# Output projections into the banks of their attention units, a ring of four PSUM banks for fills, and the expert gates multiplied over 128 rows

## The diff under test

- The output projection of unit n is written to the unit's own bank instead of bank 4 (in all but the last step). The waits on its addition to the result move: the next step's value and score matmuls wait for the banks instead of every projection.
- The ring of fills gets bank 4 as its fourth bank, and the LoRA product of the output weights (P) becomes one of its fills.
- PE_STEP is reordered: Q2 ahead of T0, T1 ahead of G0, Q4 ahead of X0, T2 ahead of W0, and W1 directly behind W0, with V2 behind both. The lists of the other engines stay.
- In the prologue two small results change banks.
- The gate matmul contracts over all 128 rows of the one-hot tile and of the gates' tile instead of the 17 that hold data; the one-hot tile is zero in the other rows.

```diff
...
-PE_STEP = [("S", 0), ("Q", 0), ("Q", 1), ("V", 0), ("T", 0), ("Q", 2), ("G", 0), ("T", 1),
-           ("Q", 3), ("O", 0), ("O", 1), ("S", 1), ("V", 1), ("P", 0), ("X", 0), ("Q", 4),
-           ("X", 1), ("G", 1), ("Q", 5), ("W", 0), ("T", 2), ("V", 2), ("W", 1), ("T", 3),
+PE_STEP = [("S", 0), ("Q", 0), ("Q", 1), ("V", 0), ("Q", 2), ("T", 0), ("T", 1), ("G", 0),
+           ("Q", 3), ("O", 0), ("O", 1), ("S", 1), ("V", 1), ("P", 0), ("Q", 4), ("X", 0),
+           ("X", 1), ("G", 1), ("Q", 5), ("T", 2), ("W", 0), ("W", 1), ("V", 2), ("T", 3),
            ("Q", 6), ("O", 2), ("O", 3), ("G", 2), ("Q", 7), ("X", 2), ("X", 3), ("V", 3),
...
-FILL_KINDS = "QVG"
+FILL_KINDS = "QVGP"
 FILL_AT = {e: j for j, e in enumerate(e for e in PE_STEP if e[0] in FILL_KINDS)}
...
          + [("Q", 0), ("Q", 1), ("V", 0), ("Q", 2), ("Q", 3), ("V", 1), ("Q", 4), ("Q", 5), ("V", 2),
-            ("Q", 6), ("Q", 7), ("V", 3), ("G1", 0), ("G1", 1), ("G1", 2)])
-RING = 3
+            ("Q", 6), ("Q", 7), ("V", 3), ("P", 0), ("G1", 0), ("G1", 1), ("G1", 2)])
+RING = 4
 FILLS_AHEAD = len(AHEAD)
...
         small = sb("small", [128, 488])
-        gate_t = w_hi[0:GK, :, 1, 0:512]
+        gate_rows = w_hi[:, :, 1, 0:512]
+        gate_t = gate_rows[0:GK]
         g_hi = w_hi[:, 0, 1, 512:512 + NB * E]
...
         UNIT_BANK = bank[0:4]
-        W_BANK = bank[4]
-        RING_BANK = bank[5:8]
+        RING_BANK = bank[5], bank[6], bank[7], bank[4]
...
         def w_bank(n, last):
-            return bank[4 + n % 2] if last else W_BANK
+            return bank[4 + n % 2] if last else UNIT_BANK[n]
...
         LG_BANK = bank[0]
-        H_BANK = bank[2], bank[3], bank[0], bank[4]
+        H_BANK = bank[4], bank[2], bank[0], bank[3]
...
         filled = sem("filled")
-        fill_kept = [sem("fill_kept0"), sem("fill_kept1"), sem("fill_kept2")]
+        fill_kept = [sem("fill_kept0"), sem("fill_kept1"), sem("fill_kept2"),
+                     sem("fill_kept3")]
         rotated = sem("rotated")
...
         w_hi_done, w_lo_done = sem("w_hi_done"), sem("w_lo_done")
-        wo_lora, wo_folded = sem("wo_lora"), sem("wo_folded")
         wo_gated, wo_hi_done, wo_lo_done = sem("wo_gated"), sem("wo_hi_done"), sem("wo_lo_done")
...
-        def gate_wo(eng, count, slot):
-
-            eng.wait_ge(wo_folded, count)
+        def gate_wo(eng, of, count, slot):
+
+            eng.wait_ge(of[1], of[3])
             eng.tensor_tensor(out=wo_raw[:, slot], in0=wo_raw[:, slot],
...
                     if kind == "PG":
-                        gate_wo(pool, p + 2, 1 - slot)
+                        gate_wo(pool, fill(p, at["P", 0]), p + 2, 1 - slot)
                     if kind == "PL":
...
-            def fold_wo(count, loaded, slot):
+            def fold_wo(of, loaded, slot):
                 dve.wait_ge(ld_wo[slot], loaded)
-                dve.wait_ge(wo_lora, count)
+                dve.wait_ge(filled, of[4])
                 view = wo_raw[:, slot]
-                dve.scalar_tensor_tensor(out=view, in0=W_BANK[:, :].rearrange("p (h n) -> p h n", h=2),
+                dve.scalar_tensor_tensor(out=view, in0=of[0].rearrange("p (h n) -> p h n", h=2),
                                          scalar=LORA_SCALE, in1=view, op0=ALU.mult, op1=ALU.add) \
-                    .then_inc(wo_folded, 1)
+                    .then_inc(of[1], 1)
...
             dve.wait_ge(mod_ready, 2)
-            dve.tensor_copy(mod_c[:, 0], bank[4][:, 0:KD])
-            dve.tensor_scalar(out=mod_c[:, 1], in0=bank[4][:, KD:2 * KD], scalar1=1.0, scalar2=None,
+            dve.tensor_copy(mod_c[:, 0], bank[3][:, 0:KD])
+            dve.tensor_scalar(out=mod_c[:, 1], in0=bank[3][:, KD:2 * KD], scalar1=1.0, scalar2=None,
                               op0=ALU.add).then_inc(cols_kept, 1)
...
                 turn(ahead("Q", n), n // 2, n)
-            fold_wo(1, 16, 0)
+            fold_wo(ahead("P", 0), 16, 0)
             for m in range(3):
                 fold(ahead("G1", m), 16, 1, m)
-            gate_wo(dve, 1, 0)
+            gate_wo(dve, ahead("P", 0), 1, 0)
             for m in range(3):
...
                     if kind == "P":
-                        fold_wo(p + 2, half * 16 + (16 + 16 * slot), 1 - slot)
+                        fold_wo(fill(p, at["P", 0]), half * 16 + (16 + 16 * slot), 1 - slot)
                     if kind == "G":
...
-            def lora_wo(loaded):
+            def lora_wo(of, loaded):
...
                 pe.wait_ge(lora_lo, loaded)
+                pe.wait_ge(of[1], of[2])
                 for h in range(2):
-                    last = pe.matmul(W_BANK[:, h * 256:h * 256 + 256],
+                    last = pe.matmul(of[0][:, h * 256:h * 256 + 256],
                                      lora_p[:, 768 + h * 128:768 + h * 128 + 128],
                                      lora_c[:, 768:1024], start=True, stop=True)
-                last.then_inc(wo_lora, 1)
+                last.then_inc(filled, 1)
...
                 for k in range(KD):
-                    last = pe.matmul(bank[4][:, j:j + 1], wm_sb[:, k, col:col + 128],
+                    last = pe.matmul(bank[3][:, j:j + 1], wm_sb[:, k, col:col + 128],
                                      sil_c[:, k:k + 1], start=k == 0, stop=k == KD - 1)
...
                     values(of, 0, n)
+                if kind == "P":
+                    lora_wo(of, 2)
                 if kind == "G1":
-                    if n == 0:
-                        lora_wo(2)
                     if n < 2:
...
                             pe.wait_ge(rotated, p * 8 + (8 + 4 * n))
+                            pe.wait_ge(w_added, p * 4 - 1 + 2 * n)
                         for b in range(4):
...
                                 pe.wait_ge(rotated, p * 8 + 12)
+                                pe.wait_ge(w_added, p * 4 + 1)
                             pe.wait_ge(v_moved[slot], half * 32 + 32)
...
                         pe.wait_ge(ol_kept, p * 4 + (2 * group + 6))
-                        pe.wait_ge(w_added, unit + 1 if at else unit)
+                        if not at:
+                            pe.wait_ge(w_added, unit)
                         if n == 3 and at:
                             pe.wait_ge(rotated, p * 8 + 16)
-                        if n == 0 and at:
-                            pe.wait_ge(wo_folded, p + 2)
+                            pe.wait_ge(w_added, p * 4 + 3)
                         for i in range(2):
...
                     if kind == "P":
-                        pe.wait_ge(w_added, p * 4 + 1)
-                        lora_wo(p + 3)
+                        lora_wo(of, p + 3)
                     if kind == "Z":
...
-                return pe.matmul(bank[6 + slot][:, :], w_hi[0:GK, slot, 0, 512:UPW],
-                                 gate_t[:, half], start=True, stop=True)
+
+                return pe.matmul(bank[6 + slot][:, :], w_hi[:, slot, 0, 512:UPW],
+                                 gate_rows[:, half], start=True, stop=True)
```

## The program it belongs to

```python
# 1024 tokens, width 256, 16 heads of 128, window 64, LoRA rank 16, 8 experts of 176
mod = (_silu(c) @ wmod).reshape(1, 6, 1, 256)           # sa, ca, ga, sb, cb, gb
h1 = _layernorm(x) * (1 + ca) + sa
h = h1 * rsqrt(mean(h1 * h1) + EPS) * norm_w
Q, K, V = (h @ W.T + h @ A.T @ B.T / 16 for each)       # then split into heads
Q, K = rope(Q), rope(K)
attn = softmax(Q @ K.T / sqrt(128) + mask)              # key in (query - 64, query]
out = (attn @ V) @ wo.T + (attn @ V) @ oA.T @ oB.T / 16
x = x + ga * (h1 + out)
h = _layernorm(x) * (1 + cb) + sb
topk_w, topk_idx = top_k(softmax(h @ gate_w.T), 2)      # weights normalised to sum 1
y = sum over the two experts of topk_w * (silu(h @ w1) * (h @ w3)) @ w2
x = x + gb * (y + (silu(h @ sw1) * (h @ sw3)) @ sw2)
```

## The kernel as it stood

| what | value |
|---|---|
| time, median of 3 runs | 515.48 us (514.93 to 515.60) |
| the profiled execution: time, span | 515.61 us, 513.8 us |
| busy: TensorE matmul, weight load | 457.6 us (89%), 388.5 us (76%) |
| busy: VectorE, ScalarE, GpSimd | 292.8 us (57%), 255.6 us (50%), 229.3 us (45%) |
| TensorE's share of the chain that ended last | 77% |
| mean granted TensorE clock | 0.96 of full speed |

### Its profile

How to read it: one execution, slowest core, us unless ns; L and a number is a source line. 1 busy time by engine, 2 the same in 40 slices (tenths; PEclk the granted TensorE clock), 3 DMA queues, 4 the chain that set the end, 5 groups by cost and what they waited for, 6 DMA issues and landing times.

```text
span 513.8 us, 10335 instructions
## 1 busy us (share of the span) xinstructions
PE 457.6 (89%) x3807; PEld 388.5 (76%) x3809; DVE 292.8 (57%) x520; ACT 255.6 (50%) x696; POOL 229.3 (45%) x176
## 2 busy tenths in 40 slices
PE   1869599999999999999999999776899999999995
PEld 0658488788788788888888888665787787787784
DVE  2995956476575566565665665535474444554444
ACT  3630546466566466565465464364555454444441
POOL 2315895444445454454454443101234554554531
PEclk9978899999999999999999999997779999999999
DMA  8910500510510500600600300700023333243311
GB/s 254 316 31 1 163 29 1 121 72 1 139 50 0 151 38 0 174 15 0 188 1 0 78 1 2 221 2 26 1 72 87 93 107 87 92 108 86 93 51 41
DMA packets 17160, 38.45 MB, mean 75 GB/s; under 512 B 2352, under 2 KB 8624, under 8 KB 16624
## 3 DMA queue, kind: packets, MB, share of 16 engines
q1 hardware_dynamic: 16880, 37.73, 25.5%
q10 hardware_dynamic: 256, 0.39, 0.3%
HBM read 29.21 MB, written 1.05 MB: 59 GB/s over the span
## 4 chain that ended last, share of the span: by engine, by line
PE 77%; DVE 13%; ACT 4%; issue 3%; DMA 2%; DVEq 0%; SPq 0%; POOL 0%; ACTq 0%; POOLq 0%
PE bank L1050 50%; PE bank L1290 8%; PE bank L1206 5%; PE bank L1182 5%; DVE o_lo L908 3%; PE bank L1193 3%; PE bank L1275 2%; DMA lora_raw<-in_lora_pairs 2%; ACT probs L620 1%; DVE w_lo L256 1%; DVE res L915 1%; DVE rot_b L781 1%; PE bank L1218 1%; PE bank L1068 1%; DVE rot_a L781 1%
## 5 line engine op out<-in xcount | busy, mean ns | idle before, releaser
L1050 PE MATMUL bank<-hi_t,w_hi 128*128 128x512 f32 x240 | 101.9, 424 | 10.4 <-DVE w_lo L256 5.7
L1050 PE MATMUL bank<-lo_t,w_hi 128*128 128x512 f32 x240 | 97.7, 407 | 0.0
L1050 PE MATMUL bank<-hi_t,w_lo 128*128 128x512 f32 x240 | 97.4, 406 | 0.0
L462 POOL TENSOR_TENSOR w_lo<-w_raw,w_hi 128x640 fp32r<-128x640 f32 x28 | 44.2, 1579 | 82.8 <-ACT w_hi L599 82.6
L620 ACT ACTIVATE probs<-probs,neg_max 128x128 f32<-128x128 f32 x128 | 49.6, 390 | 46.7 <-DVE neg_max L899 46.7
L1050 PEld LDWEIGHTS bank<-hi_t,w_hi 128*128 128x128 f32 x240 | 47.4, 198 | 20.2 <-issue 10.6
L1050 PEld LDWEIGHTS bank<-hi_t,w_lo 128*128 128x128 f32 x240 | 47.3, 197 | 10.9
L1050 PE MATMUL bank<-wo_hi,o_hi 128*128 128x256 f32 x128 | 39.1, 306 | 16.3 <-DVE o_lo L908 7.2
L1050 PEld LDWEIGHTS bank<-lo_t,w_hi 128*128 128x128 f32 x240 | 47.6, 198 | 7.2
L915 DVE TENSOR_TENSOR res<-bank,res 128x512 f32<-128x512 f32 x32 | 22.1, 692 | 49.0 <-PE bank L1050 48.8
L399 POOL TENSOR_TENSOR q_t<-rot_a 128x512 f32<-128x512 f32 x16 | 20.7, 1292 | 58.8 <-DVE rot_a L783 57.8
(11 more groups left out here) (152 smaller groups left out, 1226.5 us busy)
## 6 DMA issues: line engine op xcount, KB each, us to landing
w_raw<-in_w_up SPq DMA_DIRECT2D x28, 320.0 KB, 3.0
w_raw<-in_w_qkv SPq DMA_DIRECT2D x8, 768.0 KB, 6.2
v_off<-v_sb SPq DMA_DIRECT2D x8, 512.0 KB, 5.9
v_off<-v_sb SPq DMA_DIRECT2D x8, 448.0 KB, 4.0
wo_raw<-in_w_down SPq DMA_DIRECT2D x28, 128.0 KB, 2.0
lora_raw<-in_lora_pairs SPq DMA_DIRECT2D x9, 384.0 KB, 4.9
wo_raw<-in_w_o SPq DMA_DIRECT2D x8, 256.0 KB, 6.0
x_sb<-in_x SPq DMA_DIRECT2D x1, 1024.0 KB, 7.8
```

Source lines behind the costliest of these rows:

```text
L462: pool.tensor_tensor(out=w_lo[:, s % 2, 0, 0:UPW], in0=raw_up(s), in1=w_hi[:, s % 2, 0, 0:UPW].bitcast(f32), op=ALU.subtract) \
L1050: last = pe.matmul(dst, lhs(a, at), rhs(b, at), start=n == 1, stop=n == 3 * len(contraction), **more)
```

## Timing with the edit

New time over old: 0.947, so faster.

| | before | after |
|---|---|---|
| time, median | 515.54 us (4 runs, 514.93 to 515.83) | 488.11 us (4 runs, 486.66 to 489.67) |
| ratio, 95% interval | | 0.947 [0.9437, 0.9502] |
| the profiled execution: time, span | 515.61 us, 513.8 us | 486.66 us, 484.9 us |

The two profiled executions lie 28.9 us apart. Cut at three instructions that both traces have (the second scores of the first attention step, the scores of the last step, the first gate matmul), the windows of after say where it ends up. Columns: start:end, length, busy time (count) of PE, PEld, DVE, ACT and POOL, granted clock, DMA share, GB/s.

A forecast was written before the change was run, and what follows sets the result against it. The prediction took TensorE to bound both long stages, attention steps and experts. From 515.5 us it subtracted 11 us for the steps and 9 us for the gates, giving 495.5 us, range 489 to 505.

The forecast's parts named there:

- the price of the waits in the attention steps: Attention steps: removing TensorE's visible idle times saves 1.55 us a step over 7 steps, 11 us.
- The wait for the shared bank: Before a step's last output projection: 0.97 us idle while VectorE empties the one shared bank; a bank per unit removes it.
- The wait of the first projection: Before a step's first output projection: 0.5 us of the 0.62 us idle goes, as four transposes move into the gap.
- transposes that stand together: Attention steps: transposes that now stand together save about 0.1 us more a step.
- The gates: Expert stage: 0.97 us around each 17-row gate falls to 0.58; 0.39 us times 25 gates give 9.7 us, counted as 9.
- an odd number of rows: Expert stage: the gate's odd row count supposed to cause its 0.39 us gap, as 96-row matmuls without such a gap suggest.
- The ring of four: Ring of fills: the fourth bank was said to fill no visible idle time, so nothing was counted for it.
- The feared path to a slower kernel: Attention steps: late probability transposes delay value matmuls 2 us a step (14 us), gates gain nothing; about 518 us; slower 0.04.

## Afterwards

### Why the prediction was right in direction and too small

It forecast 495.5 us (11 us from the attention steps, 9 us from the gates, nothing from the ring of four banks), and 488.11 us were measured. The main cause of the gain is that TensorE, which bounds both long stages, lost its waits in the attention steps (14.25 us between the two profiles) and the gaps around the gates (8.88 us). The step that failed is the price of the waits in the attention steps. The forecast read them from the idle column and came to 1.55 us a step (0.97 for the last projection, 0.5 for the first, 0.1 for transposes); the runs showed 1.22 us for the last and 0.87 us for the first, 2.09 us a step. A second term, the ring of four banks, was put at nothing, although TensorE waited 1.93 us for a bank in the prologue.

In the timeline of TensorE before, these matmuls stand ahead of and behind the first matmul of a step's last projection, which starts at 135.45 us (start, duration, instruction):

```profile
134.20 0.28 PE L1050 MATMUL bank<-wo_hi,o_lo 128*128 128x256 f32 x1
...
135.67 0.28 PE L1050 MATMUL bank<-wo_lo,o_hi 128*128 128x256 f32 x1
```

- **The wait for the shared bank: right cause, wrong size.** The forecast took 0.97 us from the idle column for the step's last projection. With the projections alone moved into the banks of their units, seven steps shrank by 8.52 us, 1.22 us each. The idle column counts from the end of the matmul before, but a matmul of 256 columns lasts 0.28 us while its successor normally starts 0.12 us after it; so 0.16 us of each wait is hidden under the tail. And behind a wait the second matmul follows after 0.22 us instead of 0.12. From start to start the wait cost 1.25 - 0.12 + 0.10 = 1.23 us, in six of the seven steps. This is the first term that was mis-sized.
- **The wait of the first projection: right cause, and it vanished whole.** The forecast gave 0.5 us here, since VectorE might not be free sooner, and 0.1 us to transposes that stand together. With the new order of TensorE on top of the banks the steps shrank by another 6.12 us, 0.87 us each. From start to start 1.01 us passed here where 0.23 are usual, with 0.10 behind it, so 0.88 us in all; with the banks alone changed it was so in six of the seven steps. After the change the profile shows no idle time ahead of the projection. Four transposes (0.44 us) now fill the time of the wait, and the projection can start 0.43 us sooner, because the fill ahead of it ends earlier and VectorE, which had waited 0.47 us for it, rotates it at once behind the fold. So VectorE was free sooner. Standing together saved the transposes nothing: four take 0.44 us and eight 0.87 us.
- **The gates: right in size, wrong in the reason.** 9 us were forecast; the 128-row gate alone, put into the kernel before, brought the expert stage from 125.94 to 117.05 us and the time from 514.28 to 503.47 us. The period from gate to gate fell from 4.81 to 4.41 us. It did so for 22 of the 24 distances between gates; at the turn between the halves of the tokens the distance rose from 5.21 to 5.41 us, so 8.9 us came out and not 25 times 0.40 us. The forecast supposed an odd number of rows as the reason, and that was wrong: 64 rows gave 4.79 us. What makes the gap stays open; gate matmuls of 17 and 64 rows have it, those of 128 rows and the LoRA product of 96 rows do not. The Trainium skill, "TensorEngine Tiling (Array Packing)", section Key Properties, says that changing the tiling mode drains the TensorE. Such a drain would fit the gap if matmuls of 64 rows and fewer ran in another mode than the others, but no run here shows the mode or the draining.
- **The ring of four: a wait overlooked.** The forecast said that it fills no idle time. In the prologue the fourth fill waited 1.93 us for VectorE's first rotation, and the forecast priced no wait there. With four banks it is gone, and the first step's second scores start 2.0 us earlier in the mean of the traces. Inside the steps the ring saves nothing: 0.4 us are lost, since the first projection of a step starts 0.44 us after the transposes ahead of it and not 0.36 us; why stays open. Whether the ring shortens the end time is not settled: with three banks and all else of weight changed the kernel took 487.90 us, and with four 487.90 us beside it, in runs that scatter by 5.6 and 3.6 us.
- **What no part of the change explains.** The stretch from the last step's scores to the first gate took 62.10 us before and 60.18 us after, and 58.2 to 63.5 us over the eight traces, at a mean granted clock of 0.88 to 0.81. It is shorter where more of its matmuls run at the upper level (2.4 GHz, 0.23 us from one to the next) than at the lower (1.2 GHz, 0.43 us); in the kernel before, the first ones behind 2.79 us without TensorE work run at the lower. The changed kernel itself had 60.18 us in one trace and 61.53 us in another. This scatter, with that of the prologue, makes the two profiles lie 28.9 us apart where the medians lie 27.4 us apart.
- **The feared path to a slower kernel did not come.** Both probability transposes stand late in the new order, and ScalarE's copies were to hold up the value matmuls by 2 us a step. With the banks and TensorE's order changed, TensorE is idle for only 1.9 us in the 237.65 us of the steps, all of it in the waits of 0.27 us that stood ahead of the third projections before.

In sum, of the 7.4 us by which the forecast was too high, 3.25 us lie in the steps (14.25 against 11) and about 2 us in the prologue, by the starts of the first step's scores and not by the end times. The rest lies in stretches that scatter with the granted clock.

### What to carry to other kernels

Price a wait on a busy engine from start to start, against the usual distance of the same instruction pair, not by the idle column: here 0.97 us of idle time were 1.23 us of loss, and seven such waits made 8.5 us where the idle column had said 6.8. Where an engine never idles, look for distances that are longer than their neighbours': a lone matmul of 17 rows among full-height ones cost 0.40 us from gate to gate, and zero rows up to 128 took that away with no other instruction added. And read the prologue's timeline as well as that of the steady step before saying that a buffer more fills no gap.

### What the runs showed of the hardware

A gate matmul over 64 rows between matmuls over 128 makes nearly the same gap as one over 17: the gate-to-gate period is 4.79 us, 4.81 us with 17 rows and 4.41 us with 128. The 96-row matmuls of the LoRA product of the output weights make none, in the timeline of after:

```profile
144.61 0.40 PE L1078 MATMUL bank<-lora_c,lora_p 96*128 96x256 f32 x2
144.85 0.40 PE L1050 MATMUL bank<-hi_t,w_hi 128*128 128x512 f32 x1
```

Two of 256 columns take 0.24 us from start to start, the usual 0.12 us each.
